# Attention behind the head in 64-row tiles, and the quantised tokens transposed by DMA

### What does this kernel compute?

```python
xn = layernorm(x)                                  # x: (8, 2048, 1024) f32, one batch element a core
q, k, v = (xn @ w.T + b for w, b in (wq, wk, wv))  # 16 heads of 64
a = softmax(q @ k.T / 8) @ v                       # over 2048 keys, per head; keys with xn[..., 0] == 0 masked
attn = a @ wo.T + bo
xq = round_to_int8_scale(xn)                       # scale 127 / max|xn| of each token
wq1, wq2 = ternary(w1), ternary(w2)                # scale 1 / mean|w|, clipped to -1, 0, 1
h = silu(depthwise_conv1d(xq @ wq1.T, width 3) + cb)   # 4096 hidden
y = round_to_int8_scale(h) @ wq2.T
out = x + attn + y
```

### What does the change do?

All matmuls behind the head become 64-row tiles: the projections are cut into a lower and an upper half of the contraction, and so are the products with V, whose two halves lie in two steps that follow each other. Within a step the row halves that go to each PSUM bank are swapped, from one phase of pieces to the next, with the products with V between them. Two projection jobs, one in each bank, are worked on together. The placement of the pieces is rewritten: jobs with an earliest and a latest step, filled up to 925 ns of TensorE a step, 1115 ns where a job would come too late. The projections of V behind the head are done for two token tiles in one bank. The probabilities have seven buffers in place of five. The quantised tokens are no longer transposed by TensorE and emptied by VectorE, but by 128 DMA transposes of 128x128 on SyncE's queue, which also carries the stream's loads. The buffer z8 moves from qbuf's place to that of the first quarter of V's weights. Feed-forward is changed only in a wait for the transposes ahead of its first matmul.

```diff
-NP = 5
+NP = 7
...
+    norm_us, step_us = 1.3, 0.92
+    n_half = {"k": 8, "q": 8, "v": 16, "t": 1, "m": 1}
+    half_ns = {"k": 216, "q": 216, "v": 109, "t": 118, "m": 60}
+    scores_ns, pv_ns = 216, 123
...
+    def place_evenly():
+        limit_ns = [925] * NSTEP
+        while True:
+            pieces, misses = place_jobs(limit_ns)
+            if not misses:
+                return pieces
+            i = max(i for i in range(HS, min(misses) + 1) if limit_ns[i] == 925)
+            limit_ns[i] = 1115
...
+        def x_transpose(ti):
+            q.wait_ge(sem("xq_w"), ti + 1)
+            for c in range(NCH):
+                o = (ti % 2) * 1024 + c * 128
+                q.dma_start(out=xqTv[:, c, ti * 128:(ti + 1) * 128], in_=qbuf[:, o:o + 128],
+                            transpose=True).then_inc(sem("xq_t"), 16)
...
+            if n >= 4 and loads[n - 4][0] == "x":
+                x_transpose(loads[n - 4][1])
...
-                s.wait_ge(sem("p_pv"), i - NP + 1)
+                s.wait_ge(sem("p_pv"), pv_done[i - NP])
...
+        def half_piece(job, half, p, last):
...
+            rows = slice(64 * half, 64 * half + 64)
+            if kind in "kqv":
+                mm = project(job, p, rows, first, last)
...
+        def pv_half(g, turn):
+            first = pv_turn[g] == turn
+            if first:
+                pv_ready(g)
+            for qt in range(4):
+                for hh in range(2):
+                    r = (hh + turn) % 2
+                    mm = pv_mm(g, hh, qt, slice(64 * r, 64 * r + 64),
+                               first and g % NT == 0 and qt == 0)
+            return mm
+
+        def pv_group(i):
+            t.wait_ge(sem("p_pv"), pv_before[i])
+            for g, turn in pv_at[i]:
+                mm = pv(g) if turn is None else pv_half(g, turn)
             mm.then_inc(sem("p_pv"), 1)
+
+        written = [None, None]
+
+        def piece_phase(i, phase):
+            turn = (piece_turn[i] + phase) % 2
+            pieces = step_pieces[i][phase]
+            if not pieces:
+                return
+            if written[1 - turn] is not None:
+                name, count = written[1 - turn]
+                t.wait_ge(sem(name), count)
+                written[1 - turn] = None
+            for job, half, p, last in pieces:
+                mm = half_piece(job, half, p, last)
...
         for i in range(HS, NSTEP):
             if i + 1 < NSTEP:
                 scores(i + 1)
-            for job, p in step_pieces[i]:
-                piece(job, p)
-            for g in pv_at[i]:
-                pv(g)
-        for g in pv_at[NSTEP]:
-            pv(g)
+            piece_phase(i, 0)
+            if pv_at[i]:
+                pv_group(i)
+            piece_phase(i, 1)
+        pv_group(NSTEP)
...
-            elif kind == "x":
-                v.tensor_copy(xqTv[:, 4 * b:4 * b + 4, a * 128:(a + 1) * 128],
-                              ps.rearrange("p (c t) -> p c t", c=4)).then_inc(sem("pq_ev"), 1)
...
-                        v.wait_ge(sem("pq_pe"), jidx[("x", n - 2, 1)] + 1)
+                        v.wait_ge(sem("xq_t"), 128 * (n - 1))
...
         t.wait_ge(sem("p_e"), NSTEP)
+        t.wait_ge(sem("xq_t"), 128 * NT)
```

More of the change, by code:

```diff
@@ L107, in _build @@
     xnTv = xnT.ap().rearrange("p (c t) -> p c t", c=NCH)
+    g_z8 = nc.sbuf_tensor("z8", [128, 4 * 1024], FP8); z8 = g_z8.__enter__()
+    g_z8.__exit__(None, None, None)
     wv_sb = A(nc.sbuf_tensor("wv_sb", [128, 2 * 4096], BF16))
@@ L114, in _build @@
     strm = A(nc.sbuf_tensor("strm", [128, 4 * 1024], F32))
-    g_z8 = nc.sbuf_tensor("z8", [128, 4 * 1024], FP8); z8 = g_z8.__enter__()
-    g_z8.__exit__(None, None, None)
     qbuf = A(nc.sbuf_tensor("qbuf", [128, 2 * 1024], BF16))
@@ L165, in _build @@
                "z": [0.8, 0.8, 0.9]}
[L166 to L174, removed]
@@ L175, in _build @@
-    due = {}
+    evac_us = {"k": 0.75, "q": 0.75, "v": 0.9, "t": 0.75, "m": 1.0}
+    norm_us, step_us = 1.3, 0.92
+    n_half = {"k": 8, "q": 8, "v": 16, "t": 1, "m": 1}
+    half_ns = {"k": 216, "q": 216, "v": 109, "t": 118, "m": 60}
+    scores_ns, pv_ns = 216, 123
+    FULL = NSTEP - 4
+    pv_turn = {}
+    pv_at = {i: [] for i in range(HS, NSTEP + 1)}
+    for g in range(HS - 1, NSTEP):
+        if g >= FULL:
+            pv_at[g + 1].append((g, None))
+            continue
+        first = g + 1
+        if g >= NT and g % NT < 4:
+            first = g - g % NT + 4
+        pv_turn[g] = first % 2
+        for i in (first, first + 1):
+            pv_at[i].append((g, i % 2))
@@ L176, in _build @@
+    pv_groups, pv_done, pv_before, piece_turn = HS - 1, {g: g + 1 for g in range(HS - 1)}, {}, {}
+    for i in range(HS, NSTEP + 1):
+        pv_before[i], piece_turn[i] = pv_groups, pv_groups % 2
+        pv_at[i].sort(key=lambda e: e[0])
+        pv_groups += 1 if pv_at[i] else 0
+        for g, turn in pv_at[i]:
+            pv_done[g] = pv_groups
+    earliest, latest = {}, {}
     for it in range(NIT):
         hp, s0 = it // NQB, it * NT
-        big = [("v", (2 * it + m) % NT, 1 + (2 * it + m) // NT) for m in range(2)
-               if 2 * it + m < 3 * NT]
@@ L180, in _build @@
         if hp < NHP - 1:
[L181 to L185, removed]
-        if it >= 1:
[L187 to L193, removed]
-        for step in range(HS, NSTEP):
[L195 to L222, removed]
@@ new lines, in _build @@
+            job = ("k", hp + 1, it % NQB)
+            earliest[job] = max(HS + 1, s0 - (it % NQB) * NT + 1)
+            latest[job] = (hp + 1) * 64 + 4 * (it % NQB) - 4
+        if it >= 2:
+            job = ("q", it, 0)
+            earliest[job] = max(HS + 1, s0 - 3 * NT + 1)
+            latest[job] = s0 - 4
+        if it >= 1:
+            earliest[("t", it - 1, 0)] = s0 + 5
+            latest[("t", it - 1, 0)] = s0 + 14
+    for quarter in range(1, 4):
+        for pair in range(NT // 2):
+            job = ("v", pair, quarter)
+            earliest[job], latest[job] = HS + 1, quarter * 128 + 2 * pair - 2
@@ new lines, in place_jobs @@
+    def place_jobs(limit_ns):
+        pieces = {i: ([], []) for i in range(NSTEP)}
+        wait_list = sorted(earliest, key=lambda jb: latest[jb])
+        free_at, cur, left, misses = [HS + 2, HS + 2], [None, None], [None, None], []
+        for step in range(HS, NSTEP):
+            room = limit_ns[step] - scores_ns - pv_ns * len(pv_at[step]) + 8
+            for b in range(2):
+                ready = [jb for jb in wait_list if earliest[jb] <= step]
+                if cur[b] is None and free_at[b] <= step and ready:
+                    cur[b] = ready[0]
+                    left[b] = [n_half[cur[b][0]]] * 2
+                    bank[cur[b]] = b
+                    wait_list.remove(cur[b])
+            used = [[0, 0], [0, 0]]
+            lanes = ([], [])
+            for b in sorted((b for b in range(2) if cur[b]), key=lambda b: latest[cur[b]]):
+                job = cur[b]
+                cost, total = half_ns[job[0]], n_half[job[0]]
+                while True:
+                    options = []
+                    for phase in range(2 if pv_at[step] else 1):
+                        half = (piece_turn[step] + b + phase) % 2
+                        if left[b][half]:
+                            length = max(used[phase][b] + cost, used[phase][1 - b])
+                            length += max(used[1 - phase])
+                            if length <= room:
+                                options.append((length, -left[b][half], phase, half))
+                    if not options:
+                        break
+                    _, _, phase, half = min(options)
+                    lanes[phase].append((used[phase][b], half, job, total - left[b][half]))
+                    used[phase][b] += cost
+                    left[b][half] -= 1
+                if not any(left[b]):
+                    if step > latest[job]:
+                        misses.append(latest[job])
+                    phase = 1 if any(e[2] == job for e in lanes[1]) else 0
+                    n = max(n for n, e in enumerate(lanes[phase]) if e[2] == job)
+                    lanes[phase][n] += ("last",)
+                    cur[b], free_at[b] = None, step + 2
+            for phase in range(2):
+                pieces[step][phase].extend((e[2], e[1], e[3], len(e) == 5)
+                                           for e in sorted(lanes[phase], key=lambda e: e[:2]))
+        misses += [latest[jb] for jb in wait_list]
+        return pieces, misses
@@ L225, in _build, with ends @@
+    def place_evenly():
+        limit_ns = [925] * NSTEP
+        while True:
+            pieces, misses = place_jobs(limit_ns)
[3 more added lines that the diff above has]
+            limit_ns[i] = 1115
     bank = {j: n % 2 for n, j in enumerate(jobs)}
-    step_pieces = place_jobs()
+    step_pieces = place_evenly()
+    def ends(step):
+        return [e[0] for phase in step_pieces[step] for e in phase if e[3]]
```

(159 more changed lines are left out.)

### Where does the old version spend its time?

The page is one execution under the profiler, slowest core; times in us unless marked ns, Lnnn a source line. Parts: engine busy times, 40 slices in busy tenths (PEclk is TensorE's granted clock), DMA queues, the critical chain, the costliest instruction groups (busy, mean ns, idle before and its releaser), DMA issues.

```text
span 1125.6 us, 28290 instructions; the slowest of 8 cores (1120.3 to 1125.6 us)
## 1 busy us (share of the span) xinstructions
PE 1059.7 (94%) x9138; PEld 555.4 (49%) x9138; DVE 847.7 (75%) x1311; ACT 815.0 (72%) x1142; POOL 239.6 (21%) x262
## 2 busy tenths in 40 slices
PE   2799999999999999999879999899999999999998
PEld 1455565555565555555544444444444444444443
DVE  5648888898848888888616878777777777778766
ACT  3789999899999999999995666466666665557100
POOL 3400000000000000000120222343424332432684
PEclk9999999999999999999999999999999999999999
DMA  8777668676626868666662554484444544453362
GB/s 221 204 130 183 179 185 210 181 201 186 185 50 177 197 171 199 194 189 201 150 152 85 158 181 146 147 241 114 149 142 149 152 149 150 144 152 110 111 188 93
DMA packets 84059, 183.05 MB, mean 163 GB/s; under 512 B 24816, under 2 KB 28944, under 8 KB 83920
## 3 DMA queue, kind: packets, MB, share of 16 engines
q1 hardware_dynamic: 79248, 172.52, 52.4%
q0 software_dynamic: 4240, 8.69, 5.7%
q10 hardware_dynamic: 432, 0.04, 0.0%
HBM read 164.44 MB, written 25.17 MB: 168 GB/s over the span
## 4 chain that ended last, share of the span: by engine, by line
PE 78%; ACT 8%; DVE 6%; issue 5%; DMA 2%; POOL 1%; SPq 0%; DVEq 0%; ACTq 0%; POOLq 0%
PE psC L930 17%; PE psA L948 16%; PE psS L514 11%; PE psV L531 8%; ACT probs L417 6%; PE psQ L470 5%; PE psQ L461 5%; PE psQ L477 5%; PE psA L916 5%; PE psC L948 2%; DMA xhead<-x 1%; DVE amw L1095 1%; PE psQ L489 1%; PE psQ L483 1%; PE psS L445 1%
## 5 line engine op out<-in xcount | busy, mean ns | idle before, releaser
L417 ACT ACTIVATE probs<-psS 128x1024 bf16<-128x1024 f32 x512 | 497.5, 1031 | 34.3 <-PE psS L514 21.4
L930 PE MATMUL psC<-xqT,w1q_sb 128*128 128x512 bf16 x1024 | 241.0, 379 | 0.0
L948 PE MATMUL psA<-w2q_sb,hq 128*128 128x512 fp8e4 x896 | 212.6, 379 | 8.2 <-DVE hq L1121 8.1
L834 POOL TENSOR_TENSOR h_act<-h_act,shb_sb 128x512 f32<-128x512 f32 x128 | 165.6, 1298 | 228.2 <-DVE hq L1121 197.6
L531 PEld LDWEIGHTS psV<-v_sb,probs 128*128 128x128 bf16 x4096 | 179.7, 97 | 63.8 <-issue 18.2
L514 PE MATMUL psS<-qT,kroll 64*128 64x512 bf16 x1024 | 199.6, 385 | 10.9 <-ACT probs L417 9.7
L531 PE MATMUL psV<-v_sb,probs 128*128 128x65 bf16 x4096 | 200.6, 194 | 1.4 <-ACT probs L417 0.7
L930 PEld LDWEIGHTS psC<-xqT,w1q_sb 128*128 128x128 fp8e4 x1024 | 98.6, 98 | 114.8
L1079 DVE SCALAR_TENSOR_TENSOR u_sb<-psC,cws,u_sb 128x511 f32<-128x511 f32 x128 | 95.8, 749 | 76.9 <-ACT u_sb L859 56.5
L948 PEld LDWEIGHTS psA<-w2q_sb,hq 128*128 128x128 bf16 x896 | 86.9, 98 | 116.0 <-issue 13.5
L853 ACT ACTIVATE u_sb<-psC,edge,cws 128x1 f32<-128x1 f32 x96 | 33.8, 352 | 126.9 <-PE psC L930 126.9
(11 more groups left out here) (105 smaller groups left out, 994.3 us busy)
## 6 DMA issues: line engine op xcount, KB each, us to landing
strm<-w_t SPq DMA_DIRECT2D x128, 512.0 KB, 5.3
w2q_sb<-w2q_stage SPq DMA_DIRECT2D x112, 256.0 KB, 2.7
w1q_sb<-w1q_stage SPq DMA_DIRECT2D x64, 256.0 KB, 3.1
xhead<-x SPq DMA_DIRECT2D x16, 512.0 KB, 7.7
strm<-x SPq DMA_DIRECT2D x16, 512.0 KB, 5.2
xarea<-x SPq DMA_DIRECT2D x16, 512.0 KB, 5.8
res_stage<-xarea SPq DMA_DIRECT2D x16, 512.0 KB, 3.4
xarea<-res_stage SPq DMA_DIRECT2D x16, 512.0 KB, 6.0
```

What stands on the lines that cost most here:

```text
L417: s.activation(out=probs[:, (i % NP) * 1024:(i % NP + 1) * 1024], in_=psS[:, b * 1024:(b + 1) * 1024], func=AF.Exp, scale=0.125, bias=-B0) ...
L834: g.tensor_tensor(h_unit(r), h_unit(r), shb_unit(r), OP.mult).then_inc(sem("f_qa"), 1)
L930: mm = t.matmul(mbank(g), w1q_sb[:, o + cc * 256:o + cc * 256 + 128], xqTv[:, cc, tb * 512:tb * 512 + 512], start=(cc == 0), stop=(cc == N ...
L948: return t.matmul(gbank(k, j), hq[:, o:o + 128], w2q_sb[:, w:w + 512], start=(jc == 0), stop=(jc == NJC - 1))
```

### How long did it take before?

| | before |
|---|---|
| time, median of 3 runs | 1130.65 us (1126.77 to 1130.73) |
| the profiled execution's own time | 1127.57 us |
| its span, slowest core | 1125.6 us (all cores 1120.3 to 1125.6) |
| PE busy | 1059.7 us (94%) |
| DVE busy | 847.7 us (75%) |
| ACT busy | 815.0 us (72%) |
| PE share of the chain that ended last | 78% |
| mean granted TensorE clock, slowest core | 0.997 |

### What was expected?

TensorE was taken to set most attention steps, with ScalarE becoming the limit after the change. Exponentials at 0.939 us save 44 us, less 12 us for losses: 32 us gained, 1098 us, range 1080 to 1128.

### Did it help?

New time over old: 1.154, so slower.

The kernel with the change takes 1303.15 us (median of 4 runs, 1298.54 to 1307.18), the kernel before beside it 1128.71 us: 1.154 times as long (95% interval 1.150 to 1.159), 174 us slower. The spans of the cores lie between 1278.6 and 1302.6 us.

The account below looks back on a forecast made before the run.

Parts of the forecast that it names:

- 180 ns a step: TensorE's attention step: some 100 ns behind scores and 80 ns behind products with V go to tile-height changes; 1.10 becomes about 0.92 us.
- that term: Between the scores and the first projection, 320 ns apart: some 100 ns estimated as lost to the change of tile height.
- The 80 ns: Behind the products with V, 330 ns before the next scores: some 80 ns estimated as lost to changing tile height.
- The floor: ScalarE's limit in attention: eight exponentials in 7.51 us, 0.939 us each where nothing holds ScalarE up.
- I take 12 us off: Allowance in attention for VectorE's order of work holding TensorE and steps filled to 925 ns; leaves 32 us gained.
- the 44 us hoped for: Attention, 75 to 500 us: 406 exponentials at 0.939 us take 381 us in place of 425.
- both dangers: Small matmuls not issued at twice the rate, or 128 DMA transposes holding back loads, then VectorE, then TensorE.
- the bad case: Slow matmul issue or held-back loads give back 40 us, ending at about 1138 us; slower by over 0.5%: chance 0.13.
- 32 emptyings of VectorE: VectorE's work in attention: 32 emptyings fewer, but shorter steps, bring it from 83% busy to nearly 90%.
- The number of columns stays the same only if halves run in pairs; jobs in two banks give that mostly: TensorE's halved work in attention: condition for an unchanged column count, taken as mostly met; no separate size given.
- VectorE at nearly 90%: VectorE between 100 and 500 us: from 83% busy to nearly 90%, its order of work holding TensorE now and then.

### Why was the prediction wrong?

I had forecast 1098 us, 32 us faster, from one mechanism: with 64-row tiles alone the time lost at each change of tile height goes away, ScalarE becomes the limit, and 12 us were taken off for everything else. Measured were 1303 us, 174 us slower. The two main causes are that each burst of eight DMA transposes held back the stream's next token load, which alone costs 98 us (1226 us), and that the 64-row tiling alone costs 110 us (1238 us).

**The change of tile height was real, but only part of it was gained.** I estimated 180 ns a step, 100 behind the scores and 80 behind the products with V: 1.10 us to 0.92. Where nothing disturbs it, the changed kernel has such steps, with work of the same size (scores, two pairs of halves, products with V):

```profile
649.30 0.39 PE L587 MATMUL psS<-qT,kroll 64*128 64x512 bf16 x2
649.51 0.39 PE L532 MATMUL psQ<-xnT,wqk 64*128 64x512 bf16 x2
649.73 0.42 PE L596 MATMUL psV<-v_sb,probs 64*128 64x65 bf16 x16
650.05 0.39 PE L532 MATMUL psQ<-xnT,wqk 64*128 64x512 bf16 x2
650.27 0.39 PE L587 MATMUL psS<-qT,kroll 64*128 64x512 bf16 x2
```

The step takes 0.97 us where it took 1.10. The pieces start 210 ns behind the scores and no longer 320: that term came in. Behind the products nothing was gained (320 ns in place of 330). The 80 ns are there where scores follow: with the products in halves alone the scores start 250 ns behind them (median of 255 steps), 340 in the kernel before (304 steps). Why pieces in halves start no earlier behind them is not shown. And such steps bring little over the whole: from 75 us on, the exponentials start 0.98 us apart at the median, before 1.00, but 43 intervals of over 2 us, of which there was none before, take 202 us. The floor was read too high as well: eight exponentials ended 7.51 us after the first began, but they start 0.92 us apart, which would have made the gain 51 us and not 44; no run came near enough for it to matter.

**The step that failed was the price of what could go wrong: "I take 12 us off".** It stood for all losses; against the 44 us hoped for they came to 218 us. I had named both dangers, small matmuls not issued at twice the rate and transposes that hold up the stream, and priced them together at 40 us for the bad case. Three prices were missing.

*The transposes.* I counted 32 emptyings of VectorE as saved and gave the 128 new entries of the queue no time. One takes 1.23 us there, a burst of eight 11 us and more (11.26 in the one looked at), and the next token load stands behind them; a tile then takes 23.2 us in place of 14.4, and 15 times 8.8 us are 132 us, about VectorE's wait of 130 us. Because VectorE works in order, TensorE gets its banks late, and ScalarE its scores. That it is the order was shown: with TensorE's tiles as before, pairs of transposes between the loads instead of bursts of eight gave 1137 us in place of 1226. An estimate could have been had beforehand. The Trainium skill (VectorE: DVE Perf Modes, The three transpose paths) gives 1309 ns for a 128x128 bf16 transpose by DMA; it does not say that a queue stands for that time, but the 1.23 us of the queue seen here are near it. Another page of the Trainium skill (Advanced Engine Details and Errata, X-Bar Transpose (TRN2)) says that transposes by DMA are as fast as regular DMAs; by the queue's time they are not here: 32 KB took 1.23 us of it, a plain load of 512 KB 0.33 or 0.52 us at the median.

*The small matmuls.* The products with V came out at about the same length as before (sixteen halves or eight whole ones in 0.42 us), so nothing is gained by them, but TensorE gets about 8,100 matmuls and as many weight loads for them in place of 4,096 of each. With the products in halves alone the kernel takes 1179 us and stands 31 us in gaps of up to 3.2 us, many in the middle of a group; with all tiles in halves 44 us; with the products whole again under 1 us; and with half of the 64-row products left out 2.6 us. So the gaps come with many instructions in the time, and TensorE runs out of them: in three kernels with products in halves every gap of over 0.6 us (18, 26 and 18 of them) ends 1.0 to 1.7 us after a 16 KB transfer of instructions has ended. The profile's page counts 80 such transfers before, 79 with the DMA transposes alone, 113 with the products in halves alone, 123 with the tiles alone. Why the transfers come too late at this rate is not shown.

*The projections in halves.* "The number of columns stays the same only if halves run in pairs; jobs in two banks give that mostly" was not good enough. Projections and transposes in halves, newly placed, with whole products cost 67 us alone. Of this 44 us are planned by the placement itself for halves without a partner. The rest, some 23 us, is not settled; TensorE waits 16 us more for VectorE there (20 against 4).

**The clock I had not counted at all.** Granted were 0.82 on the mean between 100 and 500 us, before 1.00. The clock has two levels, 1.2 and 2.4 GHz, so TensorE had the lower one for about a third of that time (0.18 off the mean, at half a clock each). A 64-row matmul of 512 columns takes 0.38 us at the higher level and 0.63 us at the lower (medians). Each of the 13 times that TensorE had stood for over 5 us it went on at the lower level, and after several shorter stands of 1 to 4 us too. As an estimate, a third of 400 us at half the clock is at most 72 us of the loss. In the same stretch of the other runs it is milder: 0.91 with the tiles alone, 0.88 with the bursts alone, 0.97 with the products whole, 0.98 with the transposes in pairs, and 1.00 with the products in halves alone, where the gaps stayed at 2 us or less. Part of the larger losses above is therefore this clock; no run separates it.

**VectorE at nearly 90%** was a right worry with the wrong cause: VectorE was not too busy (204.54 us of the 400 between 100 and 500), it waited for data.

### What carries over to other kernels?

A DMA queue is an engine with an order: before work is moved to it, multiply the number of new entries by the queue's time for one, and look at which load stands behind the burst; put long entries between the loads, not ahead of the one that is waited for next. Count instructions where a tile is halved: if sixteen small matmuls take as long as eight larger ones, the halving gains nothing there and adds the risk that TensorE is fed too slowly. And when a kernel's engines run in lockstep through double buffers, a wait does not cost only itself: here TensorE went on at the lower clock after every one of over 5 us, so price a named danger by its full chain.

### What did the runs show of the hardware?

- A DMA transpose of 128x128 in bf16 occupied SyncE's queue for 1.23 us at the median (1.09 to 3.39), and landed 3.5 us after its issue at the median. In pairs between loads its time in the queue was the same (landing after 4.7 us), and 128 of them cost 10 us in all.
- Two 64-row matmuls in different row halves start within some 30 ns of each other and run side by side; between tiles of different height the next group started about 100 ns later than between tiles of the same height (320 against 210 ns behind the scores; 340 against 250 ns from the products with V to the scores).
- With about 22 matmuls a step (5590 for 250 exponentials between 100 and 500 us) TensorE stood in gaps of up to 3.6 us for which the profile shows no wait (5.5 us with the tiles alone), 44 us in all; with 12.5 a step in the kernel before (4782 for 382) such gaps came to 0.2 us, with 15.2 (4958 for 327, the products whole) to 0.7 us.
- Each of these gaps of over 0.6 us ended 1.0 to 1.7 us after a 16 KB transfer on the queue for instructions had ended (62 of 62 in three kernels).
